# A fused transformer kernel: order of the first loads, small tables moved, and matrix products of ones around the first products

**Profile.** One profiled execution on the slowest core, in us unless ns is written; L12 is line 12 of the kernel. 1 busy time (PEld: TensorE's weight loads), 2 busy tenths in 40 slices (PEclk: granted clock), 3 DMA queues, 4 the chain that ended last, 5 costly groups with the idle time before them and its releaser, 6 DMA issues.

```text
span 270.0 us, 5564 instructions; the slowest of 8 cores (265.5 to 270.0 us)
## 1 busy us (share of the span) xinstructions
PE 237.9 (88%) x1944; PEld 192.7 (71%) x1944; DVE 174.7 (65%) x440; ACT 159.0 (59%) x444; POOL 29.8 (11%) x70
## 2 busy tenths in 40 slices
PE   1997999999999999974896998899987899899896
PEld 1665678859999999752674776788875656568774
DVE  2555499755889988677757995332555565788620
ACT  2293278735677778557942996434392284379732
POOL 0002200023001000012112451100100100100010
PEclk9999899979999999997759799799999999999999
DMA  6999999989399999999200000000000000000000
GB/s 136 258 218 288 298 265 294 297 271 282 117 281 320 268 298 332 285 329 331 74 0 2 4 2 0 0 0 2 1 2 1 0 2 0 0 2 2 5 0 17
DMA packets 23035, 35.70 MB, mean 132 GB/s; under 512 B 1960, under 2 KB 19568, under 8 KB 22384
## 3 DMA queue, kind: packets, MB, share of 16 engines
q1 hardware_dynamic: 22464, 34.82, 43.8%
q10 hardware_dynamic: 544, 0.52, 0.9%
HBM read 35.23 MB, written 0.11 MB: 131 GB/s over the span
## 4 chain that ended last, share of the span: by engine, by line
PE 53%; issue 19%; DVE 15%; ACT 9%; POOL 4%; POOLq 0%; DVEq 0%; ACTq 0%
PE ring L680 7%; PE attn_out L877 6%; PE ring L866 5%; PE attn_out L824 4%; ACT P L1005 4%; PE turned L766 4%; PE ring L739 3%; PE turned L656 3%; PE ring L857 3%; PE attn_out L841 3%; PE attn_out L802 3%; DVE P_turned L1360 2%; DVE negm L1333 2%; ACT P L1015 2%; DVE keys_self L1279 2%
## 5 line engine op out<-in xcount | busy, mean ns | idle before, releaser
L1005 ACT ACTIVATE P<-ring,negm 112x112 f32<-112x112 f32 (+1 forms) x80 | 34.8, 449 | 21.0 <-DVE negm L1333 20.4
L766 PEld LDWEIGHTS turned<-ident,P 112*125 112x125 f32 (+1 forms) x208 | 29.3, 177 | 13.9 <-DVE P_turned L1360 5.0
L766 PE MATMUL turned<-ident,P 112*125 112x112 f32 (+1 forms) x208 | 35.5, 286 | 2.5 <-DVE P_turned L1360 1.6
L1333 DVE TENSOR_REDUCE negm<-ring 112x1 f32<-112x375 f32 (+1 forms) x44 | 24.3, 560 | 8.7 <-PE ring L747 5.8
L1360 DVE TENSOR_TENSOR P_turned<-turned,P_turned 125x336 f16<-125x336 f32 (+1 forms) x44 | 23.4, 531 | 4.8 <-ACT P_turned L1026 4.3
L1111 POOL TENSOR_TENSOR nrm<-mv,neghalf 112x1 f32<-112x1 f32 x11 | 6.4, 579 | 170.6 <-DVE mv L1186 170.6
L1005 ACT ACTIVATE P<-ring,negm,dmul 112x112 f32<-112x112 f32 (+1 forms) x32 | 17.7, 563 | 7.0 <-POOL negm L1119 7.0
L1026 ACT ACTIVATE P_turned<-turned 125x336 f16<-125x336 f32 (+1 forms) x44 | 20.8, 476 | 1.3 <-PE turned L766 1.2
L739 PE MATMUL ring<-keys_context_plain,keys_self 128*112 128x375 f16 x96 | 20.0, 328 | 0.3 <-DVE keys_self L1279 0.2
L656 PE MATMUL turned<-causal,ident 112*112 112x448 bf16 x69 | 18.4, 390 | 0.0
L802 PEld LDWEIGHTS attn_out<-values_context,P_turned 125*128 125x128 f16 (+1 forms) x336 | 15.5, 98 | 1.8 <-DVE P_turned L1360 1.0
(11 more groups left out here) (209 smaller groups left out, 544.1 us busy)
## 6 DMA issues: line engine op xcount, KB each, us to landing
late_w<-in_L_xattn_e_w_dram SPq DMA_DIRECT2D x12, 1024.0 KB, 13.3
ff_w<-in_L_xattn_e_w_dram SPq DMA_DIRECT2D x2, 1024.0 KB, 16.2
attn_w<-in_L_xattn_e_w_dram SPq DMA_DIRECT2D x2, 1024.0 KB, 12.1
late_w<-in_L_xattn_wkv_dram SPq DMA_DIRECT2D x1, 2048.0 KB, 13.7
ff_w<-in_L_xattn_ff_w_dram SPq DMA_DIRECT2D x1, 2048.0 KB, 14.5
rows<-in_rows_dram SPq DMA_DIRECT2D x1, 1680.0 KB, 16.5
ff_w<-in_L_xattn_ff_w_dram SPq DMA_DIRECT2D x1, 1024.0 KB, 17.2
attn_w<-in_L_xattn_wq_dram SPq DMA_DIRECT2D x1, 1024.0 KB, 15.4
```

The costliest lines, as they stand in the source:

```text
L766: last = pe.transpose(TP[j % 2][0:w, i * T:(i + 1) * T], P[0:T, j % NP, i * w:(i + 1) * w], ident[0:T, 0:T])
L1005: last = act.activation(P[0:T, j % NP, cs], frm[0:T, cs], ACT.Exp, bias=negm[:, j % 4, i:i + 1], scale=scale, accum_out=sums[:, parity(L), ...
L1333: dve.tensor_reduce(negm[:, j % 4, 0:L.per], src, AX.X, ALU.max, negate=True).then_inc(s["max_done"], 1)
```

**Starting point.**

| what | before |
| --- | --- |
| time, median of 3 runs (range) | 271.25 us (270.5 to 271.25) |
| profiled execution: its own time, span of its slowest core | 271.81 us, 270.0 us |
| spans of the eight cores | 265.5 to 270.0 us |
| mean granted TensorE clock of the cores | 0.949 (the slowest) to 0.974 |
| TensorE matmul busy, VectorE, ScalarE, GpSimd | 237.9, 174.7, 159.0, 29.8 us |
| DMA in the first 30 us of the slowest core | 6.90 MB |

**Reference program.**

```python
def _attn(q_in, k_in, v_in, wq, bq, wk, bk, wv, bv, wo, bo, causal):
    Q = (q_in @ wq + bq).reshape(Bq, Sq, H, HD)          # H = 16, HD = 16
    Kp = (k_in @ wk + bk).reshape(Bq, Sk, H, HD)
    V = (v_in @ wv + bv).reshape(Bq, Sk, H, HD)
    scores = jnp.einsum('bqhd,bkhd->bhqk', Q, Kp) / jnp.sqrt(jnp.float32(HD))
    if causal:
        scores = jnp.where(jnp.tril(jnp.ones((Sq, Sk), bool)), scores, -jnp.inf)
    a = jax.nn.softmax(scores, axis=-1)
    return jnp.einsum('bhqk,bkhd->bqhd', a, V).reshape(Bq, Sq, Dm) @ wo + bo
...
x = _layernorm(x + _attn(x, x, x, sa_wq, ..., True), ln1_g, ln1_b)
x = _layernorm(x + _attn(x, encoder_output, encoder_output, ca_wq, ..., False), ln2_g, ln2_b)
x = _layernorm(x + _moe(x, router_w, router_b, e_w1, e_b1, e_w2, e_b2), ln3_g, ln3_b)
```

**Patch.** The load of `cols` goes to the head of ScalarE's queue, ahead of `wk`; `wq` moves to SyncE's queue, third after `x` and `ident`, where `cols` was. `rows` is split: its first four rows (448 KB) now come behind `wo`, the other eleven behind the cross-attention's `wq` and `wo`, with a semaphore of their own for the later readers. The small tables are made in two pieces, one in the normalisation ahead of the cross-attention and one in that ahead of the router. VectorE first fills a 128x448 bf16 piece of a free buffer with ones, and TensorE multiplies ones by ones (448 columns each, result unread): ten times before it waits for `ident`, once ahead of `k0`, three times between `k0` and `q0`, once between `k1` and `s0`. `causal16` is loaded ahead of `ident16`.

```diff
--- before.py
+++ after.py
@@ -65,6 +65,7 @@
     "L0_xattn_ln3_g", "L0_xattn_ln3_b", "L1_xattn_a1_bo", "L1_xattn_a2_bo", "L1_xattn_ff_b2", "L2_xattn_bo",
     "L3_xattn_attn_proj_b", "L3_xattn_ca_proj_b", "L3_xattn_proj_b"])}
 NROW = len(ROWS)
+FIRST_ROWS = 4
 
 WEIGHTS = {
     "L0_xattn_sa_wq": (D, D, False), "L0_xattn_sa_wk": (D, D, False), "L0_xattn_sa_wv": (D, D, False),
@@ -129,7 +130,7 @@
 
 
 SELF_ORDER = {
-    "plain": "k0 q0 k1 s0 mx0 q1 s1 mx1 ex0 ex1 v s2 mx2 ve tp0 s3 mx3 rs0 te0 ex2 | tp1 beat4 av0 te1 ex3 | beat2 tp2 av1 fin0 te2 rs1 |"
+    "plain": "k0 warm3 q0 k1 warm1 s0 mx0 q1 s1 mx1 ex0 ex1 v s2 mx2 ve tp0 s3 mx3 rs0 te0 ex2 | tp1 beat4 av0 te1 ex3 | beat2 tp2 av1 fin0 te2 rs1 |"
              " tp3 bits tro0 av2 te3 | seed av3 wh |",
     "wide": "q0 q1 s0 mx0 q2 s1 mx1 ex0 q3 ex1 s2 mx2 tp0 s3 mx3 rs0 te0 ex2 | tp1 av0 te1 ex3 | tp2 av1 fin0 te2 rs1 |"
             " tp3 bits tro0 av2 te3 | seed wh0 av3 wh1 |",
@@ -181,6 +182,10 @@
         for part in SELF_ORDER["wide" if L.wide else "quant" if L.quant else "plain"].split("|"):
             for word in part.split():
                 kind = word.rstrip("0123456789")
+                if kind == "warm":
+                    if L is L0SA:
+                        out.append(("warm", L, int(word[4:])))
+                    continue
                 if kind == "beat" and L is not L3SA:
                     continue
                 out.append((kind, L) + ((int(word[len(kind):]),) if len(kind) < len(word) else ()) + ((1,) if kind == "beat" else ()))
@@ -251,10 +256,10 @@
     k3, v3 = context(L3CA)
     k2 = [[("k2", L2AT, mt), ("k2e", L2AT, mt)] for mt in range(8)]
     v2 = [[("v2", L2AT, h), ("v2e", L2AT, h)] for h in range(4)]
-    out = attention_steps(L0SA, after=[("cols", None), ("tables", None)], fill=[k0[0], k0[1], v0[0]])
-    out += attention_steps(L0CA, gap=[v0[1][0], v0[2][0]], first=[v0[1][1]], between=[v0[2][1]], fill=[[] for _ in range(17)] + [[("bt", ROUTE)]])
+    out = attention_steps(L0SA, after=[("cols", None)], fill=[k0[0], k0[1], v0[0]])
+    out += attention_steps(L0CA, gap=[v0[1][0], v0[2][0]], first=[v0[1][1]], between=[v0[2][1]], window=[("tables", None, 0)], fill=[[] for _ in range(17)] + [[("bt", ROUTE)]])
     out.insert(out.index(("wo", L0CA)), ("ws", None, 0, 0))
-    out += [("tab", None, "gelu"), ("ln", ROUTE), ("lnx", ROUTE), ("beat", ROUTE, 9), ("trx", ROUTE, 0), ("trx", ROUTE, 1), ("beat", ROUTE, 2),
+    out += [("tab", None, "gelu"), ("ln", ROUTE), ("tables", None, 1), ("lnx", ROUTE), ("beat", ROUTE, 9), ("trx", ROUTE, 0), ("trx", ROUTE, 1), ("beat", ROUTE, 2),
             ("xb", ROUTE), ("ws", None, 0, 1), ("hs", ROUTE)]
     beside = {0: [("rt1", ROUTE)], 4: [("rt2", ROUTE)], 5: [("rt3", ROUTE), ("cl", L2AT)], 6: [("cln", L2AT)],
               7: [("ctr", L2AT, 0)], 8: [("ctr", L2AT, 1)]}
@@ -463,6 +468,8 @@
         raw_values = w2_low[0:MC, :].bitcast(F32).rearrange("p (c n) -> p c n", n=D)
         gate = sb("gate", [128, GM, T])
         gates = [gate[:], kS[:].rearrange("p a b -> p (a b)")[:, FT * D // 2:FT * D // 2 + GM * T].rearrange("p (m n) -> p m n", m=GM)]
+        ones_words = gate[:].rearrange("p m n -> p (m n)")[:, 0:2 * T]
+        ones = ones_words.bitcast(BF16)
         euler = sb("euler", [T, E])
         lg, ex, pr = sb("lg", [T, E]), sb("exr", [T, E]), sb("pr", [T, E])
         rt, top, topi, topf = sb("rt", [T, 8]), sb("top", [T, 8]), sb("topi", [T, 8], U32), sb("topf", [T, 8])
@@ -476,7 +483,7 @@
         X = O[0]
 
         s = {n: sem(n) for n in [
-            "ident_in", "cols_in", "half_in", "x_in", "ctx_in", "ctok_in", "rows_in", "route_in", "tables_done", "rows_done", "pad_done",
+            "ident_in", "cols_in", "half_in", "x_in", "ctx_in", "ctok_in", "rows_in", "late_rows_in", "ones_done", "route_in", "tables_done", "rows_done", "pad_done",
             "ring_full", "xb_done", "pool_chain", "dve_chain", "act_chain", "stats_read", "stat_done", "rstd_done", "x_full", "x_copied", "bits_set", "seeded_act", "seeded_dve", "out_ready", "xn_done", "ctok_normed",
             "part_done", "clipped", "context_clipped", "context_int", "int_done", "int_act", "q_masked", "max_done", "rq_done", "rc_done", "whole_max", "scaled_dve",
             "scaled_act", "tp_done", "tp_hi", "turned", "av_done",
@@ -599,18 +606,20 @@
 
                 sp.dma_start(x[:], t["x"]).then_inc(s["x_in"], 16)
                 sp.dma_start(ident[:], t["ident"]).then_inc(s["ident_in"], 16)
-                sp.dma_start(cols[:], t["cols"]).then_inc(s["cols_in"], 16)
+                load(sp, L0_ATTN[0])
+                sp.dma_start(causal16[:], t["causal16"]).then_inc(s["half_in"], 16)
                 sp.dma_start(ident16[:], t["ident16"]).then_inc(s["half_in"], 16)
-                sp.dma_start(causal16[:], t["causal16"]).then_inc(s["half_in"], 16)
                 load(sp, L0_ATTN[2])
                 sp.dma_start(cT[:], t["ctxT"].rearrange("(k p) m -> p k m", p=128)).then_inc(s["ctx_in"], 16)
                 load(sp, L0_ATTN[4])
                 load(sp, L0_ATTN[5])
-                sp.dma_start(rows[:], t["rows"].rearrange("(o r) d -> o r d", o=1).to_broadcast([T, NROW, D])
-                             ).then_inc(s["rows_in"], 16)
                 load(sp, L0_ATTN[3])
+                sp.dma_start(rows[:, 0:FIRST_ROWS], t["rows"][0:FIRST_ROWS].rearrange("(o r) d -> o r d", o=1)
+                             .to_broadcast([T, FIRST_ROWS, D])).then_inc(s["rows_in"], 16)
                 load(sp, L0_ATTN[6])
                 load(sp, L0_ATTN[7])
+                sp.dma_start(rows[:, FIRST_ROWS:NROW], t["rows"][FIRST_ROWS:NROW].rearrange("(o r) d -> o r d", o=1)
+                             .to_broadcast([T, NROW - FIRST_ROWS, D])).then_inc(s["late_rows_in"], 16)
                 load(sp, "L0_xattn_router_w")
                 sp.dma_start(ctok[:], t["ctx_1024"][0:T, :]).then_inc(s["ctok_in"], 16)
                 sp.dma_start(iota[:], t["iota"]).then_inc(s["route_in"], 16)
@@ -642,13 +651,20 @@
 
             @block.tensor
             def _(pe):
+
+                pe.wait_ge(s["ones_done"], 1)
+                for i in range(10):
+                    pe.matmul(TP[0][0:T, 0:4 * T], ones[0:T, 0:T], ones[0:T, :], start=True, stop=True)
                 pe.wait_ge(s["ident_in"], 16)
                 for st in steps:
                     kind, L, a, key = st[0], st[1], st[2:], key_of(st)
                     if kind in RING:
                         wait_bank(pe, key)
                         to = ring_bank(key)
-                    if kind == "beat":
+                    if kind in ("cols", "warm"):
+                        for i in range(a[0] if a else 1):
+                            pe.matmul(TP[0][0:T, 0:4 * T], ones[0:T, 0:T], ones[0:T, :], start=True, stop=True)
+                    elif kind == "beat":
 
 
                         empty = O[1] if len(a) > 1 else TP[0]
@@ -899,8 +915,8 @@
             @block.scalar
             def _(act):
 
-                for name in (L0_ATTN[1], L0_ATTN[0]):
-                    load(act, name)
+                act.dma_start(cols[:], t["cols"]).then_inc(s["cols_in"], 16)
+                load(act, L0_ATTN[1])
                 act.wait_ge(s["pad_done"], 1)
                 act.activation(touched[:], neghalf[:], ACT.Exp)
                 for st in steps:
@@ -914,7 +930,7 @@
                         wait_full(act, key)
                         act.activation(hT[:, 1, :], frm[:, 0:T], ACT.Identity, bias=col(L.pre[1], 1), scale=col(L.pre[0], 1)
                                        ).then_inc(ring_mark(key), 1)
-                    elif kind == "tables":
+                    elif kind == "hs":
                         act.wait_ge(s["tables_done"], 1)
                     elif kind == "ln" and copied(L):
 
@@ -1089,11 +1105,13 @@
                     kind, L, a, key = st[0], st[1], st[2:], key_of(st)
                     if kind == "cols":
                         pool.wait_ge(s["cols_in"], 16)
-                    elif kind == "tables":
+                    elif kind == "hs":
                         pool.wait_ge(s["tables_done"], 1)
                     elif kind == "xb" and L.replace:
 
                         pool.wait_ge(s["xn_done"], plan.normed["ln", L.name] + 1)
+                        if L is ROUTE:
+                            pool.wait_ge(s["late_rows_in"], 16)
                         link(pool.tensor_tensor(xb[:], xn[:], row(L.pre[0]), ALU.mult))
                         pool.tensor_tensor(xb[:], xb[:], row(L.pre[1]), ALU.add).then_inc(s["xb_done"], 1)
                     elif kind == "xb":
@@ -1147,6 +1165,7 @@
                     ins.then_inc(s["dve_chain"], 1)
                     dve.wait_ge(s["dve_chain"], chain[0])
 
+                dve.memset(ones_words, 1.0).then_inc(s["ones_done"], 1)
                 dve.memset(neghalf[:], -0.5)
 
                 dve.memset(stats[:, :, 6:8], 0.0)
@@ -1159,7 +1178,7 @@
                         frm = ring_bank(key)
```

(5 more changed lines are left out.)

**Effect.** New time over old: 0.9857, so faster.

The changed kernel took 268.27 us (median of 6 runs, lowest 266.39; 268.04 us without the run of 282.33 us) against 271.25 us before (6 runs): ratio 0.9857, 95% interval 0.9808 to 0.9905, so it is 1.4% faster, clear of the noise. Run once more beside the later experiments it took 268.47 us against 271.44 us, ratio 0.9877 (0.9814 to 0.9941). Ratios and mean spans leave out runs in which the cores of one die took longer at a lower granted clock than the other's: plain cases are one run of the changed kernel (282.33 us), two with ones and split rows (281.92 and 294.39 us) and one of the kernel before (288.33 us), where cores were granted 0.80 to 0.88; the medians of the other kernels are over all their runs.

What follows compares the result with a forecast made beforehand. The first 24 us were taken as bound by loads, VectorE and TensorE together; 2.2 us from earlier first scores plus 0.31 us from early rows made about 2.5, 2.4 reaching the end: 268.8 us, range 266.4 to 270.7.

Steps and rivals of the forecast that it cites:

- The pace of TensorE at the start: Kernel start: ones bring TensorE to full pace, first key product ends near 6.8 us, first scores at about 9.5, not 11.8.
- Ones between the products cost about 0.8 us: Among the first key, query and score products: the four ones in between cost about 0.8 us, partly in waits for wq.
- `cols` first and the tables out of the way: Before the first scores: masked keys can start when the first key product ends, without the 1.26 us wait and tables.
- The rival built on this step: Kernel start: only the cols and tables part counts, about 1 us, giving 270.2 us; no separate chance given.
- Early rows worth 0.31 us: At the first attention's output product: early rows take away a wait of 0.31 us.
- The shift reaches the end: From the start to the kernel's end: of about 2.5 us gained, 2.4 us reach the end.
- The clock near 24 us: Rival, 22 to 30 us: another 8 us low-clock stretch on the slowest core costs 1.7 us, about 272.5 us; no separate chance.

**Why the prediction was right, and where its sum was not.**

The prediction was 268.8 us with a range of 266.4 to 270.7, a gain of 2.4 us; measured were 268.27 us against 271.25, and 268.47 against 271.44 in a second set, a gain of 3.0 us both times.

**Main cause of the outcome.** Two parts of the change together, each worth next to nothing by itself: the products of ones raise TensorE's pace at the start, and the split of `rows`, with the output weights `wo` loaded ahead of them, takes a late transfer out of the way. With the ones alone added to the kernel before, the time was 270.89 us against 271.18 (ratio 1.0001, 0.9961 to 1.0041): the first row maximum came 1.1 us earlier, but TensorE then waited up to 2.3 us for a seed made from `rows`, a transfer of 1,680 KB that landed at 20 to 22 us. With all but the ones, the time was 270.6 us (0.9974, 0.9937 to 1.0011): `rows` was early, but the start ran at half pace. With the ones and the split rows alone added to the kernel before, two undisturbed runs took 267.8 and 266.15 us, as good as the whole change, as far as two runs tell. In the traces the first normalisation starts at 26.31 us before (mean of the cores), 26.24 and 26.04 with one part missing, 25.04 with just the two, 24.82 and 24.53 in the changed kernel.

**The pace of TensorE at the start: right in kind, too large.** The prediction had full pace from the first key product on, and the first row maximum at 9.5 instead of 11.8 us (it wrote "first scores"; 11.8 us is the start of their maximum, they themselves start at 10.09 us). The mean of the cores moved from 11.10 to 10.19 us (9.71 in the second profile), and on the core that the prediction read, from 11.83 to 11.32. That core ran its twelve key and query products at half pace again (1.20 + 1.89 us against 2.88), behind ten products of ones; other cores had full pace at 6 us. The moment at which the pace rises differs from core to core by some 4 us. The Trainium skill, "TensorE: Matmul & The Clock Gate", Part 1 (The HAM clock gate), says that the number of slow matmuls at a kernel's start varies from run to run; the traces show such a spread between the cores of one execution, with 0.67 to 1.20 us for the same four key-product matmuls. Behind the first row maximum the pace gave another 0.5 us: with early rows and no wait for the seed, the way to the output product took 12.16 us without the ones and 11.67 us with them (means of the cores).

**Ones between the products cost about 0.8 us: likely wrong in sign.** The prediction took the ones between the key, query and score products as a cost. With the first ten ones alone, and none between, the time was 270.01 us (0.9967, 0.9925 to 1.0008), 1.5 us above the changed kernel; the intervals just overlap, and part of it arose in later stages. One core of that kernel had full pace at 5.7 us (0.67 us for four matmuls), waited 0.82 us for `wq`, and was at half pace again at 8.4 us (1.70 us for the first scores). That the wait did it is not shown: three cores of the kernel before with ones alone, and one with ones and split rows, stood idle 0.85 to 1.08 us just ahead of the first scores and ran them at full pace (0.92 us).

**`cols` first and the tables out of the way: the step that failed.** The prediction let the masked keys, held by the wait for `cols` (1.26 us) and the tables (7.64 to 8.36 us), set the first scores. On the core that it read they did: the twelve products end at 9.22 us, the first keys at about 9.5 us, and only then comes the first matmul of the scores, after 0.49 us of idle time. Slowest core of the kernel before, then its fifth core, where the profile names the keys:

```profile
9.71 0.59 PE L734 MATMUL ring<-causal,ident 112*112 112x448 bf16 x1 [0.49 <-issue]
```

```profile
9.17 0.59 PE L734 MATMUL ring<-causal,ident 112*112 112x448 bf16 x1 [0.49 <-DVE keys_self L1296]
```

Four of its eight cores have such a wait, of 0.28 to 0.60 us. What the prediction gave no price is the new order of loads (it names waits for `wq` only within the 0.8 us of the ones). With it (and without ones) `cols` landed at 3.6 instead of 6.9 us, but `wk` at 5.2 instead of 4.6 us and `wq` at 7.1 instead of 6.3 us (means of the cores), and TensorE waited 0.28 to 1.56 us for `wq` on six cores. The masked keys started 1.0 us earlier and the scores 0.1 us (9.38 against 9.46 us): one wait was traded for another. With the old order, ones and split rows, the keys held one core's scores by 1.06 us, and yet the first scores came at 9.38 us, against 9.24 us in the changed kernel's first profile. The rival built on this step, 270.2 us by `cols` and the tables alone, was not run as such; with both of them and the early rows, and no ones, the kernel took 270.6 us and was 0.1 us earlier at the first normalisation. With the tables put back into the changed kernel, its start was unchanged (first normalisation 24.67 us); its time of 269.18 us (0.9933, 0.9888 to 0.9978) leaves open whether the move of the tables is worth something elsewhere.

**Early rows worth 0.31 us: mis-sized.** That was the wait on one core of the kernel before, at its old pace; the mean over its cores is 0.23 us (idle on four of eight). Removing it gained next to nothing: from the first row maximum to the output product the cores needed 12.18 us before, and 12.16 us with early rows and without ones, when none waited for the seed. With the ones in and `rows` late they needed 12.97 us, and with both 11.67 us. So the term is at most 0.2 us as it stood, and 1.3 us (12.97 - 11.67) once the work ahead of it is faster.

**The shift reaches the end: right.** No stage between the first normalisation and the end lost it to a transfer; the stretch from the router's normalisation to the next (24.84 us before, in seven of eight cores) took 24.96 us, 0.12 us longer. It is 24.84 us with the ones and the split rows alone, and 24.96 us with the tables put back, so neither the rows nor the place of the tables makes it. What the slow forms share is the order of the first loads of `cols`, `wk` and `wq`, and a wait of GpSimd and ScalarE for the tables' semaphore in the router's stretch; the wait is the likelier of the two, which is argued, not shown.

**The clock near 24 us: named as the risk, it went the other way.** The prediction feared another stretch at half clock on the slowest core, 272.5 us (its terms as given, 271.25 + 1.7, make 272.95). Eight value products took 2.8 to 3.6 us in 6 of 8 cores before, at half clock, and 1.89 us in 7 of 8 cores after (6 of 8 in the second profile). A core with the stretch needed 30.6 to 31.6 us from the first to the second normalisation before, one without it 29.8. Over the cores that is 0.87 us of the gain (30.83 to 29.96), and 0.72 in the second profile: about what the prediction had too much for the pace, so the time came out right partly by two errors that cancel, and that is luck.

The start (1.5 and 1.8 us) and this clock make 2.3 and 2.5 us of the 4.0 and 3.3 us by which the mean span of a core fell from the profile before to the two of the changed kernel. The rest, 1.7 and 0.8 us, arose in the three steps from the fifth to the eighth normalisation, from about 112 to 187 us: 72.3 us before, 70.9 and 71.6 us after. The change touches nothing there. Cores of one execution differ by 1 us in the first of these steps (21.34 to 22.40 us before), with a granted clock of 0.84 over 22 us on a fast one and 0.76 on a slow one. Over all runs the mean span fell by 2.5 to 2.6 us only, so some of that rest is the draw of the profiled runs; how much is open.

Why fewer cores have the stretch near 24 us is open: it was in 11 of 16 cores with `rows` whole and in 16 of 48 with `rows` split, with or without ones. A long wait of TensorE just before may deepen it: with the ones alone added to the kernel before, the two cores that waited 2.29 and 1.82 us for the seed had a granted clock of 0.57 from 22 to 30 us, but one that waited 1.97 us had 0.79, the usual figure of a core with the stretch.

**What to carry to other kernels.**

Look for the second wait behind the first before pricing either: a transfer that lands just as its reader is free shows a wait of 0.3 us and is worth 1.3 us once the reader comes earlier, and two changes that each measure as nothing can give 1% together. If constant products are to raise TensorE's pace ahead of the first real ones, try filling the later waits for weights too; here the kernel with them was 1.5 us faster by the medians. And when a load is moved forward, look at what moves back: `cols` came 3.3 us earlier, `wk` and `wq` 0.6 and 0.8 us later, and the first scores gained 0.1 us.

**What the runs showed of the hardware.**

- The granted clock of the records is 1.00 from the start, while matmuls there run at half their later pace: in the kernel before, 12 in 2.88 us with a clock of 1.00 in the stretches 5 to 7 and 7 to 9 us, against 1.53 us at the end. The pace at the start has to be read from durations. Two stretches of the kernel before, slowest core, granted clock last but two:

```profile
5.00:7.00 2.00, 1.29 (x5) 0.98 (x6) 0.46 (x2) 0.00 (x0) 0.00 (x0) 1.00 0.88 167
7.00:9.00 2.00, 2.00 (x11) 1.95 (x10) 1.36 (x8) 0.35 (x1) 0.00 (x0) 1.00 0.95 256
```

- The pace rose at different times on cores that did the same work: in the changed kernel the first score product ran at full pace on all eight cores (0.92 us), but the first key product took between 0.67 and 1.20 us.
- An idle time of 0.85 to 1.08 us just ahead of the first scores left four cores of the kernels with the old order of loads and ones at full pace (0.92 us for two matmuls).
- The half-clock stretch near 24 us cost a core 0.9 to 2.0 us from one normalisation to the next (30.6 to 31.7 us instead of 29.8).
- One broadcast of 15 rows to 112 partitions (1,680 KB) landed at 20 to 22 us, and the 256 KB of `wo` issued behind it at 21.8 us (mean of the cores before); with `wo` ahead of the split rows it landed at 14.1 to 15.4 us (means of the cores of six profiles).
